# Cross-attention and FP4 feed-forward on 8 cores: second layer norm's statistics and the weight copies out of PSUM move to ScalarE, in a new instruction order

**Trace summary.** How to read it: one execution, slowest core, us unless ns; L and a number is a source line. 1 busy time by engine, 2 the same in 40 slices (tenths; PEclk the granted TensorE clock), 3 DMA queues, 4 the chain that set the end, 5 groups by cost and what they waited for, 6 DMA issues and landing times.

```text
span 123.8 us, 1821 instructions; the slowest of 8 cores (121.2 to 123.8 us)
## 1 busy us (share of the span) xinstructions
PE 87.5 (71%) x552; PEld 56.6 (46%) x552; DVE 105.7 (85%) x262; ACT 59.8 (48%) x97; POOL 57.2 (46%) x74
## 2 busy tenths in 40 slices
PE   0153336929879736978169974867989899979991
PEld 0143206707756622433123553324475557858870
DVE  0627799699999995999999499999999999999831
ACT  4003089440483779852152476813756337745530
POOL 6072769937152448342500039754735675570100
PEclk9999999999999999999955999999999999999999
DMA  3799980000000000000000000000000000202031
GB/s 79 183 290 281 299 307 23 0 0 3 0 0 5 0 0 0 3 0 0 0 0 0 0 3 5 3 0 0 0 0 0 0 5 0 93 0 85 0 127 42
DMA packets 2969, 5.68 MB, mean 46 GB/s; under 512 B 336, under 2 KB 720, under 8 KB 2960
## 3 DMA queue, kind: packets, MB, share of 16 engines
q1 hardware_dynamic: 2960, 5.57, 14.5%
HBM read 4.52 MB, written 1.05 MB: 45 GB/s over the span
## 4 chain that ended last, share of the span: by engine, by line
DVE 47%; PE 21%; issue 15%; DMA 8%; SPq 2%; ACT 2%; POOL 1%; DVEq 0%
DMA w_v<-w_dn_dram 8%; PE gu_ps L1421 8%; DVE h_hl L1017 6%; DVE ln_stats L724 3%; DVE gu_hl L840 3%; DVE h L947 3%; DVE x L886 3%; DVE h_scale L954 3%; DVE h_grid L1009 3%; DVE h L1001 3%; PE down_ps L1444 2%; PE att_ps L1444 2%; DVE ln_shift L739 2%; ACT zT L601 2%; DVE w_v L820 2%
## 5 line engine op out<-in xcount | busy, mean ns | idle before, releaser
L1421 PE MATMUL gu_ps<-wgu,zT 128*128 128x512 f16 (+1 forms) x144 | 34.3, 395 | 4.9 <-DVE h L947 3.8
L1421 PEld LDWEIGHTS gu_ps<-wgu,zT 128*128 128x128 f16 x144 | 14.5, 105 | 22.9 <-issue 10.0
L417 POOL TENSOR_TENSOR h<-h,h_inv 128x704 f32<-128x704 f32 x7 | 11.7, 1675 | 23.0 <-DVE h_inv L963 23.0
L611 ACT ACTIVATE silu<-gu_ps,gu_exp 128x256 f32<-128x256 f32 (+1 forms) x16 | 8.7, 553 | 16.4 <-PE gu_ps L1421 16.4
L404 POOL TENSOR_TENSOR w_v<-w_v,w_inv 128x1024 f32<-128x1024 f32 (+2 forms) x5 | 11.0, 2200 | 9.3 <-DVE w_inv L769 9.3
L625 ACT ACTIVATE hT<-hT_ps 128x640 f16<-128x640 f16 (+1 forms) x16 | 11.5, 752 | 7.0 <-PE hT_ps L1432 7.0
L398 POOL TENSOR_TENSOR ln_rstd<-ln_vareps,minus_half 128x2 f32<-128x2 f32 x8 | 7.7, 968 | 9.5 <-DVE ln_vareps L734 9.4
L1444 PE MATMUL down_ps<-wd,hT 128*128 128x256 f16 x55 | 10.4, 274 | 0.9 <-DVE x L1025 0.9
L1312 PE MATMUL att_ps<-ctxT_c,xT_in 128*128 128x64 f32 x32 | 7.8, 426 | 3.7 <-DMA xT_in<-xT_dram 3.7
L947 DVE SCALAR_TENSOR_TENSOR h<-gu_ps,gu_exp,silu 128x256 f32<-128x256 f32 (+1 forms) x16 | 8.7, 566 | 1.9 <-ACT silu L611 1.8
L746 DVE TENSOR_REDUCE w_scale<-w_v 128x32 f32<-128x512 f32 (+3 forms) x6 | 5.5, 911 | 5.5 <-DMA w_v<-w_gu_dram 5.0
(11 more groups left out here) (131 smaller groups left out, 204.9 us busy)
## 6 DMA issues: line engine op xcount, KB each, us to landing
x_in<-x_dram SPq DMA_DIRECT2D x4, 256.0 KB, 9.6
xT_in<-xT_dram SPq DMA_DIRECT2D x4, 256.0 KB, 9.7
out_dram<-x SPq DMA_DIRECT2D x3, 256.0 KB, 2.1
w_v<-w_dn_dram SPq DMA_DIRECT2D x2, 352.0 KB, 10.2
w_v<-w_gu_dram SPq DMA_DIRECT2D x2, 256.0 KB, 3.4
w_v<-w_gu_dram SPq DMA_DIRECT2D x1, 512.0 KB, 8.0
w_v<-w_gu_dram SPq DMA_DIRECT2D x1, 384.0 KB, 9.6
out_dram<-x SPq DMA_DIRECT2D x2, 128.0 KB, 1.7
```

The source lines that it names most:

```text
L417: pool.tensor_tensor(v, v, over_h_blocks(h_inv[:, n]), ALU.mult).then_inc(h_v_ready[n], 1)
L611: act.activation(by_chunk(silu[n % 2][:])[:, c, :], gate_view()[:, c, :], ACT.Silu, scale=gu_exp[:, 0:1]).then_inc(silu_ready if part else ...
L1421: last = pe.matmul(gu_ps[:, a * P:b * P], zT[q][:, t, zh, c, :], wgu[:, wh, c, a * P:b * P], start=(i == 0), stop=(i == len(steps) - 1))
```

**Old kernel.**

| | before |
|---|---|
| time, median of 3 runs | 124.62 us (124.57 to 125.1) |
| profiled execution, its own time | 125.63 us |
| its span on the slowest core | 123.8 us (cores 121.2 to 123.8) |
| DVE busy | 105.7 us, 85%, 262 instructions |
| ACT busy | 59.8 us, 48%, 97 instructions |
| PE (matmul) busy | 87.5 us, 71% |
| POOL busy | 57.2 us, 46% |
| DVE idle, largest causes | 5.0 us for w_gu loads, 2.2 us for x loads, 1.9 us for PE's att_ps at the end, 1.8 us for ACT's silu |

**Reference program.**

```python
# x: (16, 512, 256), ctx: (16, 64, 256), w_gate and w_up: (704, 256), w_down: (256, 704); all float32
def layernorm(x):
    m, v = mean(x), var(x)                    # over the last axis
    return (x - m) / sqrt(v + 1e-5)

def attention(q, ctx):
    probs = softmax(einsum('bld,bvd->blv', q, ctx))
    return einsum('blv,bvd->bld', probs, ctx)

def fp4(x):                                   # in blocks of 16 of the last axis
    scale = max(max(abs(block)) / 6, 1e-12)
    return nearest_of(0, .5, 1, 1.5, 2, 3, 4, 6)(abs(x / scale)) * sign(x) * scale

def fp4_linear(x, w):
    return einsum('bsk,nk->bsn', fp4(x), fp4(w))

x = x + attention(layernorm(x), ctx)
z = layernorm(x)                              # the second layer norm
h = silu(fp4_linear(z, w_gate)) * fp4_linear(z, w_up)
x = x + fp4_linear(h, w_down)
```

**Modification.** The eleven weight copies are all made by ACT. The variance of x1 comes from ACT: `squares` computes (S - 256 x)^2 with the row's sum S as bias and adds it up along the row, and the result is divided by 256^3. S comes from `add_attention`, which adds up what it writes. The first layer norm stays on DVE with the same instructions. The lists of calls of DVE, ACT, POOL and PE are in another order.

```diff
-        SAVED_BY_DVE = (2, 4, 8, 10)
+        rows_sum = sb("rows_sum", [P, 2, PAIRS, PAIR])
+        rows_squares = sb("rows_squares", [P, 2, PAIRS, PAIR])
...
 # ACT
             def save_gu(i):
                 act.wait_ge(wT_ready, i + 1)
-                if i >= 1 and (i in SAVED_BY_DVE) != (i - 1 in SAVED_BY_DVE):
-                    act.wait_ge(wT_saved, i)
...
+            def squares(which, q, t):
+                act.wait_ge(x1_ready[q], t + 1)
+                act.activation(z[q][:, :, t, :], by_place(x1[q][:, t, :]), ACT.Square, bias=rows_sum[:, which, q, t:t + 1],
+                               scale=-float(D), accum_out=rows_squares[:, which, q, t:t + 1]).then_inc(squares_ready[which], 1)
...
 # DVE
-            def moments(which, q, t):      # which == 1: bn_stats of x1
-            def mean_and_variance(which, q, t):
+            def moments(q, t):             # of x_in only
+            def mean_and_variance(q, t):
...
             def variance_plus_eps(which, q):
...
+                    dve.wait_ge(squares_ready[which], PAIR * ((q if which else LN1_ON_ACT.index(q)) + 1))
+                    var, factor = rows_squares[:, which, q, :], 1.0 / D ** 3
+                dve.tensor_scalar(ln_vareps[i][:], var, factor, LN_EPS, ALU.mult, ALU.add).then_inc(ln_vareps_ready[which], 1)
...
-            def save_gu(i):
-                dve.tensor_copy(dst, src).then_inc(wT_saved, 1)
-            def save_dn(i):
-                dve.tensor_copy(dst, src).then_inc(wT_saved, 1)
...
             def add_attention(q, t):
                 dve.scalar_tensor_tensor(x1[q][:, t, :], mix_view(q)[:, t * D:(t + 1) * D], p_inv[:, q, t:t + 1],
-                                         x_in[q][:, t, :], ALU.mult, ALU.add).then_inc(x1_ready[q], 1)
+                                         x_in[q][:, t, :], ALU.mult, ALU.add,
+                                         accum_out=rows_sum[:, 1, q, t:t + 1]).then_inc(x1_ready[q], 1)
```

The order, in the stretch around the second pair's attention on ACT and in the last stretch of DVE:

```diff
 # ACT
             save_probsT(1)
+            w_floored(2)
+            normalise(0, 0)
+            normalise(0, 1)
+            exps(2, 0)
+            exps(2, 1)
+            squares(1, 1, 0)
+            squares(1, 1, 1)
+            save_probsT(2)
             save_gu(0)
             save_gu(1)
-            exps(2, 0)
-            exps(2, 1)
-            normalise(0, 0)
-            normalise(0, 1)
-            save_probsT(2)
...
 # DVE
             h_block_max(7)
-            h_times_scale(4, 0)
+            h_block_scale(7)
             h_times_scale(5, 0)
-            h_block_scale(7)
-            h_times_scale(4, 1)
             h_inverse(7)
-            h_round_up(6)
             h_times_scale(5, 1)
+            add_down(2)
+            add_down(3)
...
```

More of the change, by code:

```diff
@@ L124, in xattn_fp4_ffn_kernel @@
         x1 = [sb(f"x1_{q}", [P, PAIR, D]) for q in range(PAIRS)]
-        ln_stats = [sb(f"ln_stats{i}", [P, PAIR, 6]) for i in range(2 * PAIRS)]
-        ln_mv = [sb(f"ln_mv{i}", [P, PAIR, 2]) for i in range(2 * PAIRS)]
+        ln_stats = [sb(f"ln_stats{i}", [P, PAIR, 6]) for i in range(PAIRS)]
+        ln_mv = [sb(f"ln_mv{i}", [P, PAIR, 2]) for i in range(PAIRS)]
         ln_vareps = [sb(f"ln_vareps{i}", [P, PAIR]) for i in range(2 * PAIRS)]
@@ L192, in xattn_fp4_ffn_kernel @@
         x1_ready = per_pair("x1_ready")
+        squares_ready = [sem(f"ln{i + 1}_squares_ready") for i in range(2)]
         z_ready = per_pair("z_ready")
@@ L310, in chunks_of_part @@
             return slice(GU[1][0], CH) if part else slice(0, GU[0][1])
+        LN1_ON_ACT = ()
+        LN1_ON_DVE = [q for q in range(PAIRS) if q not in LN1_ON_ACT]
         ZS_ON_POOL = (1, 2, 3)
@@ L500, in _ @@
             z_scale_high(2)
-            z_scale_low(2)
+            z_over_scale(1)
+            z_over_scale(2)
             h_over_scale(0)
-            h_over_scale(2)
-            rstd(1, 3)
+            scale_times_exponent(0)
             h_scale_high(0)
             h_scale_high(1)
-            scale_times_exponent(0)
+            h_scale_low(0)
+            z_scale_low(2)
             scale_times_exponent(1)
-            h_scale_low(0)
             h_scale_low(1)
[L511 to L515, removed]
+            h_over_scale(2)
             h_scale_high(2)
-            h_scale_low(2)
-            h_over_scale(4)
-            scale_times_exponent(4)
             half_of_down_exponent()
             out_factor(0)
-            h_scale_high(4)
-            h_scale_low(4)
-            h_over_scale(5)
+            rstd(1, 3)
+            scale_times_exponent(2)
+            h_scale_low(2)
+            h_over_scale(3)
+            z_scale_high(3)
+            z_scale_low(3)
+            z_over_scale(3)
+            h_over_scale(4)
             out_factor(1)
@@ L527, in _ @@
             out_factor(3)
+            h_over_scale(5)
+            h_scale_high(4)
+            scale_times_exponent(4)
+            h_scale_low(4)
             h_over_scale(6)
@@ L632, in _ @@
             w_magnitude(1)
+            save_probsT(0)
             w_above_floor(1)
             w_floored(1)
-            save_probsT(0)
             w_magnitude(2)
             w_above_floor(2)
-            w_floored(2)
+            squares(1, 0, 0)
+            squares(1, 0, 1)
             exps(1, 0)
@@ L641, in _ @@
             save_probsT(1)
+            w_floored(2)
[6 more added lines that the diff above has]
+            save_probsT(2)
             save_gu(0)
             save_gu(1)
-            exps(2, 0)
-            exps(2, 1)
-            normalise(0, 0)
-            normalise(0, 1)
-            save_probsT(2)
+            z_magnitude(0)
+            normalise(1, 0)
+            normalise(1, 1)
+            save_gu(2)
+            squares(1, 2, 0)
+            squares(1, 2, 1)
+            w_magnitude(3)
             save_gu(3)
-            z_magnitude(0)
-            w_magnitude(3)
             w_above_floor(3)
             w_floored(3)
-            normalise(1, 0)
-            normalise(1, 1)
             save_zT(0)
+            w_magnitude(4)
             normalise(2, 0)
             normalise(2, 1)
+            save_gu(4)
+            save_gu(5)
             exps(3, 0)
-            w_magnitude(4)
-            save_gu(5)
             exps(3, 1)
@@ L664, in _ @@
             silu_of_gate(0, 1)
+            save_probsT(3)
             z_magnitude(1)
+            silu_of_gate(1, 0)
+            silu_of_gate(1, 1)
+            save_zT(1)
             z_magnitude(2)
-            silu_of_gate(1, 1)
-            silu_of_gate(1, 0)
-            save_zT(1)
             h_magnitude(0)
+            h_magnitude(1)
             silu_of_gate(2, 0)
-            save_probsT(3)
             silu_of_gate(2, 1)
-            h_magnitude(1)
-            silu_of_gate(3, 0)
             save_dn(0)
             save_dn(1)
+            save_dn(2)
+            silu_of_gate(3, 0)
+            squares(1, 3, 0)
+            squares(1, 3, 1)
+            silu_of_gate(3, 1)
             h_magnitude(2)
+            save_zT(2)
             save_dn(3)
+            save_dn(4)
             normalise(3, 0)
             normalise(3, 1)
-            save_zT(2)
-            silu_of_gate(3, 1)
             silu_of_gate(4, 0)
+            save_hT(0, 0)
             silu_of_gate(4, 1)
@@ L1032, in _ @@
             w_inverse(0)
[L1033 to L1036, removed]
+            moments(0, 0)
+            mean_and_variance(0, 0)
+            moments(0, 1)
+            mean_and_variance(0, 1)
             variance_plus_eps(0, 0)
@@ L1044, in _ @@
             score_max(0)
+            score_bias(0)
             w_block_scale(2)
             w_block_scale(3)
-            score_bias(0)
             w_reciprocal(2)
             w_inverse(2)
-            w_round_up(0)
[L1051 to L1058, removed]
+            moments(1, 0)
+            moments(1, 1)
+            w_tops(0)
+            moments(2, 0)
+            moments(2, 1)
+            mean_and_variance(1, 0)
+            mean_and_variance(1, 1)
+            w_top_of_matrix(0)
+            variance_plus_eps(0, 1)
+            w_round_up(0)
             w_top_exponent(0)
             w_round_back(0)
-            w_block_max(4)
+            prob_inverse(0)
+            mean_and_variance(2, 0)
+            mean_and_variance(2, 1)
+            moments(3, 0)
+            moments(3, 1)
+            add_attention(0, 0)
+            add_attention(0, 1)
+            score_max(1)
             w_exponent(0)
             w_exponent_inverse(0)
[L1064 to L1072, removed]
             score_bias(1)
+            w_scale_high(0)
+            variance_plus_eps(0, 2)
             variance_plus_eps(1, 0)
-            w_scale_high(0)
-            w_reciprocal(3)
+            w_times_scale(0, 0)
             w_scale_low(0)
@@ new lines, in _ @@
+            score_max(2)
+            z_block_max(0)
+            score_bias(2)
+            z_block_scale(0)
+            prob_inverse(1)
+            add_attention(1, 0)
+            z_inverse(0)
```

(129 more changed lines are left out.)

216 lines of the change are left out of this document (66 added, 150 removed).

**Predicted.** The prediction took VectorE to bound the kernel where the change acts: 124.6 - 5.5 (work removed) + 0.5 (row sum) + 1.4 (new waits) = 121.0 us, with 118.2 to 124.4 us in 8 of 10 cases.

**After the run.** The kernel now needs 10.5% less time.

| | before | after |
|---|---|---|
| time, median | 124.66 us | 112.31 us |
| ratio after to before | | 0.895 (95% interval 0.888 to 0.902) |
| profiled execution, its own time | 125.63 us | 112.57 us |
| its span on the slowest core | 123.8 us | 110.8 us |
| DVE busy | 105.7 us | 93.3 us |

DVE's busy time fell by 12.4 us and its idle time hardly changed. On the eight cores DVE is busy 105.4 to 106.3 us before and 92.5 to 93.3 us after.

The account below looks back on a forecast made before the run.

Parts of the forecast that it names:

- direction: Whole kernel: faster by over 0.5% with chance 0.80, within 0.5% with 0.07, slower by over 0.5% with 0.13.
- What bounds the kernel: VectorE, where the change acts: 90% busy or more nearly unbroken from the second eighth of the span, its work paid in full.
- The work removed: On VectorE, x1 statistics 3.3 us, aggregation 1.2 us, three large copies 2.0 us: 6.5 us busy, 5.5 us of the chain.
- The row sum in the addition: On VectorE, the attention addition also delivers a row sum: at most half of ScalarE's 194 ns, 8 x 0.07 = 0.5 us.
- The squares and copies on ACT: ScalarE gets eight squares, 6.3 us, and three large copies, 3.1 us; room in total, but not everywhere.
- New waits: VectorE meets waits covered so far, for silu, the transposes and the last down products: 1.4 us added.
- The other side: VectorE waits for ScalarE at its list's head, about 0.8 us at each of eight squares, 6.4 us: 126.0 us; slower, chance 0.13.

**Why the prediction was right in direction and wrong in size.**

The prediction said 121.0 us, and the kernel takes 112.3 us. The main cause of the measured 12.4 us (13.1 us by the ratio) is the new order of the lists, not the work that left DVE. With the statistics of x1 and the four copies back on DVE and the new order kept, the kernel took 116.7 us, 6.6% or 8.2 us below the kernel before. With the work moved and the order left nearly as it was, it took 123.9 us, 0.8% or 1.0 us below. Both together give 10.5%.

- **What bounds the kernel.** The prediction said that VectorE does, as it was 90% busy for most of the span, and that it paid for its work in full. It has the largest share of the chain before (47%), and its busy time fell from 105.7 to 93.3 us with the span by 13.0 us. But in the old order 5.1 us less busy time gave 1.0 us, so there it did not pay in full. That the direction came out as forecast is in part luck: most of the gain came from a cause that the sum did not have.
- **The work removed, put at 6.5 us busy.** Right in size. 3.2 + 1.1 + 2.3 = 6.6 us of instructions disappeared (the sum had the three large copies, and a fourth of 0.3 us went too). The estimate that 5.5 us of it lie on the chain, 5.0 us less the row sum, was wrong for the old order and near for the new one. In the old order the moved work gave 1.0 us, as DVE's idle time rose by 3.3 us. In the new order it gives the step from 116.7 to 112.3 us, by the ratios 4.9 us.
- **The row sum in the addition, put at 0.5 us.** It is a separate instruction of 84 to 92 ns, 8 of them, 0.8 us. The prediction gave "at most half" of ScalarE's 194 ns, which is 8 x 97 ns = 0.8 us, and then counted 8 x 0.07 us. The Trainium skill, page "VectorE: DVE Perf Modes", section "Two Vector instructions with no wait between them", says that an operation which also writes out its accumulator is two instructions; the trace agrees.
- **The squares and copies on ACT, put at 6.3 and 3.1 us.** The squares took 506 + 190 ns each, 4.0 + 1.5 us busy; ACT is busy 66.2 us, up 6.4 us. The copies were 1.01 us each, as forecast. ACT had the room in the new order; in the old one PE's waits for zT, which ACT copies, grew by 1.6 us.
- **New waits, put at 1.4 us, and the order, put at nothing.** This is the step that failed. The prediction treated the new order only as a risk, as a source of waits, and had no term for what it gives. The terms on both sides of the sum were those of moved work. The order gave 8.2 us by itself. The waits named did grow, for silu from 1.8 to 2.6 us and for the last down product from 1.9 to 2.9 us, but others fell, and DVE's idle time went from 18.1 to 17.5 us.
- **The other side, 126.0 us if ACT were late for each square.** Did not happen. On ACT only 2.1 us are spent waiting for x1 ahead of the squares, and DVE has no wait of note for them.

What the order does is made up of many places. Further runs put the new order in force stretch by stretch with the new work in place: from 123.9 us (all old) to 119.9 us with the new order up to the first gate matmul, to 116.8 us with it up to the last transposes of the down weights, to 112.3 us with all of it; by the ratios these steps are 4.1, 3.4 and 4.7 us. Two things in it can be named.

First, DVE's instructions that GpSimd (POOL) holds up. With the same 262 instructions as before, DVE is busy 7.0 us less in the new order. Before, an instruction on 128x2 elements took 2.10 us and others of about 0.5 to 0.7 us took 1.8 to 2.0 us, each while a GpSimd instruction was running. With four groups of calls in the old kernel moved away from there, DVE was busy 3.5 us less and the kernel took 123.6 us, 1.1% less. So this is a real part, but only 40% of it came out as time in that list, and one of the four blocks only passed on: a neighbour of 0.17 us took 2.14 us, on six of the eight cores. Two smaller moves were made in kernels of mixed order. One took a blocked multiply near the end from 1.85 to 0.53 us, and the kernel took about 0.7 us less; the other put one pair's rounding behind another's, the block passed to the next instruction, and the kernel took about 0.8 us less. In both the intervals overlap, so neither gain is shown.

Second, PE's pause ahead of the third tile. In the kernel before 5.2 us lay between the second and the third tile's gate matmuls, and the third tile's 18 took 6.0 us; after, it was 2.8 us and they took 3.9 us. With the moved work, the new order up to the first gate matmul and the old order behind, it was 5.5 us and 6.6 us; with the new order in that stretch too, 2.8 us and 3.9 us. The whole stretch was reordered for this. Moving only the two calls that were thought to make the pause left 4.7 us of it.

What stays open is how the order's gain divides between these two and the rest, above all in the last stretch, which gave 4.7 us. The kernel with only that stretch in the old order has a wait of 2.9 us for h at the seam that neither pure order has, so part of the 4.7 us may belong to the seam, and the 3.4 us of the middle may be too small by as much. No run reordered the list of ACT, POOL or PE alone, so which engine's order matters is open too.

**What to carry to other kernels.**

When a change comes with a new order of all engines, price the order by itself. Look for instructions that take several times the usual time of their shape: the excess over the kernel after was 5.5 us in four groups here, and the mean of a group (682 ns where 511 ns is usual) shows it before any timeline is read. Work taken off a busy engine is only worth its time if the lists around it are ordered for that: the same removal gave 1.0 us in the old order and about 4.9 us in the new one. And moving a blocked instruction aside gives less than its excess: four moves together gave 40% of what they took off DVE's busy time here, since the block can go to its neighbour (2.14 us in place of 0.17 us, 1.73 us in place of 0.41 us) or to the other engine.

**What the runs showed of the hardware that was not expected.**

- The blocking goes both ways and shifts. With four groups of DVE's calls moved in the kernel before, two GpSimd products of 1.16 us took 4.53 us together, and a VectorE instruction with one input tensor (128x44) took 2.14 us in place of 0.17 us.
- It still happens in the kernel after, once for 1.60 us:

```profile
38.64 1.60 DVE L876 SCALAR_TENSOR_TENSOR s_bias<-s_max,ln_rstd 128x2 f32<-128x2 f32 x1
```

```profile
38.56 1.67 POOL L411 TENSOR_TENSOR w_v<-w_v,w_inv 128x704 f32<-128x704 f32 x1
```

  DVE's two-element instruction was issued 0.08 us after GpSimd's and ended with it, at 40.24 and 40.23 us.
- The granted clock fell behind a pause of PE in the kernel before: on the slowest core it was 1.00 while PE stood for 3.1 us ahead of the third tile and 0.61 over that tile's 18 gate matmuls, which took 6.04 us. After, PE's pause there was shorter, the clock stayed at 1.00 and they took 3.9 us, where 3.73 us is what the later tiles need. On all eight cores they took 5.1 to 6.2 us before and 3.9 us after.
- The first tile's 18 gate matmuls took 5.53 us before and 6.69 us after, and the granted clock does not account for that: it was 1.00 over the 5.53 us, 0.55 over the 6.69 us, and on another core after 1.00 over 6.16 us. Why this tile is slow in both kernels is not shown.
